# One exponential per step for both heads of a pair in a causal attention kernel

**Profile.** How to read it: one execution, slowest core, us unless ns; L and a number is a source line. 1 busy time by engine, 2 the same in 40 slices (tenths; PEclk the granted TensorE clock), 3 DMA queues, 4 the chain that set the end, 5 groups by cost and what they waited for, 6 DMA issues and landing times.

```text
span 1135.4 us, 19464 instructions
## 1 busy us (share of the span) xinstructions
PE 1029.2 (91%) x6590; PEld 612.5 (54%) x6590; DVE 768.4 (68%) x1251; ACT 613.2 (54%) x1163; POOL 641.4 (56%) x339
## 2 busy tenths in 40 slices
PE   4696699899989999999999999999999989998868
PEld 3575355555554555455546554655465545653446
DVE  8668677657766676667666766676658675756575
ACT  4755354655475537554665466545644564544644
POOL 4303156675667556846683667466846684575730
PEclk9995599999999999999999999999999999998989
DMA  8023320242024201510150106020512042200311
GB/s 245 2 75 77 90 57 1 56 112 57 1 57 112 55 0 43 123 39 17 25 141 20 35 3 145 20 53 0 141 26 55 0 117 50 56 1 0 106 44 38
DMA packets 40137, 65.19 MB, mean 57 GB/s; under 512 B 6720, under 2 KB 12064, under 8 KB 39840
## 3 DMA queue, kind: packets, MB, share of 16 engines
q1 hardware_dynamic: 40096, 64.64, 22.4%
HBM read 13.24 MB, written 1.05 MB: 13 GB/s over the span
## 4 chain that ended last, share of the span: by engine, by line
PE 69%; DVE 12%; ACT 8%; DMA 4%; issue 4%; SPq 2%; POOL 1%; ACTq 0%; DVEq 0%; POOLq 0%
PE psum L832 18%; PE psum L849 13%; PE psum L772 10%; PE psum L851 9%; ACT psum L1095 5%; DMA k_sides<-parts 4%; PE psum L759 3%; PE psum L815 3%; PE psum L698 2%; PE psum L802 2%; PE psum L788 1%; PE psum L855 1%; DVE row_max L1348 1%; DVE xn L1195 1%; ACT probs L1121 1%
## 5 line engine op out<-in xcount | busy, mean ns | idle before, releaser
L546 POOL TENSOR_TENSOR rowacc<-probs,rowacc 128x1024 f32<-128x1024 f32 (+3 forms) x264 | 522.1, 1978 | 120.2 <-ACT probs L1121 105.8
L1121 ACT ACTIVATE probs<-psum 128x512 f32<-128x512 f32 (+3 forms) x640 | 315.2, 531 | 352.8 <-PE psum L851 195.4
L1348 DVE TENSOR_REDUCE row_max<-psum 128x2 f32<-128x1024 f32 (+3 forms) x320 | 333.1, 1063 | 130.2 <-PE psum L778 70.3
L849 PE MATMUL psum<-q_sides,k_sides 128*128 128x512 f32 (+3 forms) x640 | 276.1, 432 | 13.6 <-ACT probs L1121 12.6
L832 PE MATMUL psum<-probs,latent 128*64 128x512 f32 (+3 forms) x1280 | 276.5, 554 | 0.0
L851 PE MATMUL psum<-q_sides,k_sides 128*128 128x512 f32 (+3 forms) x640 | 237.6, 371 | 0.0
L849 PEld LDWEIGHTS psum<-q_sides,k_sides 128*128 128x128 f32 x640 | 123.2, 193 | 111.4 <-ACT probs L1121 51.3
L546 POOL TENSOR_TENSOR rowacc<-probs 128x1024 f32<-128x1024 f32 x24 | 57.3, 2386 | 192.6 <-ACT probs L1121 192.6
L772 PE MATMUL psum<-k_sides,q_sides 64*128 64x512 f32 (+3 forms) x640 | 140.9, 461 | 26.9 <-DMA k_sides<-parts 16.7
L1095 ACT COPY psum<-psum 32x512 f32<-32x512 f32 x256 | 141.4, 552 | 31.6 <-PE psum L759 24.0
L832 PEld LDWEIGHTS psum<-probs,latent 128*64 128x64 f32 x1280 | 79.4, 139 | 118.6 <-issue 89.3
(11 more groups left out here) (113 smaller groups left out, 959.9 us busy)
## 6 DMA issues: line engine op xcount, KB each, us to landing
q_sides<-parts SPq DMA_DIRECT2D x64, 256.0 KB, 3.6
k_sides<-parts SPq DMA_DIRECT2D x64, 256.0 KB, 3.7
q_sides<-parts SPq DMA_DIRECT2D x64, 128.0 KB, 3.6
k_sides<-parts SPq DMA_DIRECT2D x64, 128.0 KB, 2.9
f_sb<-in_L_ffn_f_dram SPq DMA_DIRECT2D x2, 2048.0 KB, 9.1
x_sb<-in_L_attn_x_dram SPq DMA_DIRECT2D x4, 256.0 KB, 3.5
cos_sb<-in_rope_cos_dram SPq DMA_DIRECT2D x4, 256.0 KB, 4.9
sin_sb<-in_rope_sin_dram SPq DMA_DIRECT2D x4, 256.0 KB, 6.6
```

Source lines behind the costliest of these rows:

```text
L546: nc.gpsimd.tensor_tensor(acc, slot[:, :, q0:512], before, ALU.add).then_inc(acc_done, 1)
L849: nc.tensor.matmul(psum[:, h, q0:512], k_twice[:, h, keys], q_split[:, h, cols], start=True, stop=False)
L1121: nc.scalar.activation(probs[:, (UNIT_START[b] + i) % 4, h, q0:512], psum[:, h, q0:512], ACT.Exp, scale=DH ** -0.5).then_inc(exp_done, 1)
L1348: nc.vector.reduce_max(row_max[:, :, tt, blk % 2, c:c + 1], psum[:, 2 + 2 * turn:4 + 2 * turn, 0:n], AX_X).then_inc(duo_free[turn], 1)
```

**Starting point.**

- time, median of 3 runs: 1144.18 us (1139.65 to 1147.18)
- profiled execution: time, span: 1137.76 us, 1135.4 us
- TensorE (PE) busy: 1029.2 us, 91%
- VectorE (DVE) busy: 768.4 us, 68%
- GpSimd (POOL) busy: 641.4 us, 56%
- ScalarE (ACT) busy: 613.2 us, 54%
- exponentials (L1121): 640 instructions, 315.2 us
- granted TensorE clock, mean: 0.956 of full speed

**Reference program.**

```python
q = rope(einsum('bsd,qd->bsq', x, wq));  kv_latent = einsum('bsd,ld->bsl', x, w_kv_down)
k = rope(einsum('bsl,ql->bsq', kv_latent, w_k_up));  v = einsum('bsl,ql->bsq', kv_latent, w_v_up)
scores = einsum('bhsd,bhtd->bhst', q, k) / sqrt(64) + causal
out = einsum('bhst,bhtd->bhsd', softmax(scores), v)
x = x + einsum('bsq,dq->bsd', out, wo)
```

**Patch.** The exponential of a step is one instruction over both banks, 128 x 2 x n columns, and `exp_done` counts one a step. It waits for the scores of both heads, and the scores of either head wait for it. All waits on `exp_done` are counted anew.

```diff
@@ scores, TensorE
+                wait(pe, exp_done, n)
                 for h in range(2):
-                    wait(pe, exp_done, 2 * n + h - 1)
                     nc.tensor.matmul(psum[:, h, q0:512], k_twice[:, h, keys], q_split[:, h, cols],
@@ exps, ScalarE
-                for h in range(2):
-                    if h == 0:
-                        wait(act, pv_done, n - 3)
-                        if not (isinstance(n, int) and n < 4):
-                            act.wait_ge(acc_done, accs_until(p, b, i - 4))
-                    act.wait_ge(scores_ready, 2 * n + h + 1)
-                    nc.scalar.activation(probs[:, (UNIT_START[b] + i) % 4, h, q0:512], psum[:, h, q0:512],
-                                         ACT.Exp, scale=DH ** -0.5).then_inc(exp_done, 1)
+                wait(act, pv_done, n - 3)
+                if not (isinstance(n, int) and n < 4):
+                    act.wait_ge(acc_done, accs_until(p, b, i - 4))
+                act.wait_ge(scores_ready, 2 * n + 2)
+                nc.scalar.activation(probs[:, (UNIT_START[b] + i) % 4, :, q0:512], psum[:, 0:2, q0:512],
+                                     ACT.Exp, scale=DH ** -0.5).then_inc(exp_done, 1)
@@ pv on TensorE, and the same on GpSimd
-                pe.wait_ge(exp_done, 2 * (n + 1))
+                pe.wait_ge(exp_done, n + 1)
```

More of the change, by code:

```diff
@@ L449, in _ @@
             pair_moves(PAIRS - 1, True)
-            sp.wait_ge(exp_done, 2 * STEPS * PAIRS)
+            sp.wait_ge(exp_done, STEPS * PAIRS)
             load_f1()
@@ L532, in pair_steps @@
                         slot = probs[:, (UNIT_START[b] + i) % 4, :, :]
-                        pool.wait_ge(exp_done, 2 * (n + 1))
+                        pool.wait_ge(exp_done, n + 1)
                         acc = rowacc[:, b % 2, :, q0:512]
@@ L643, in dispatch @@
                     else:
-                        pe.wait_ge(exp_done, 2 * STEPS * PAIRS)
+                        pe.wait_ge(exp_done, STEPS * PAIRS)
                         if i == 3:
```

**Forecast.** TensorE, busy 91%, sets the pace. Exposed even steps cost 0.93 + 7 x 0.5 + 3 x 0.4 = 5.6 us a head pair, 45 us over eight; a quarter absorbed leaves +35 us: 1,179 us, between 1,157 and 1,200.

**Effect.** The kernel now needs 7.5% more time.

| | before | after |
|---|---|---|
| time, median | 1145.26 us (4 runs) | 1230.34 us (4 runs, 1227.46 to 1232.25) |
| ratio | | 1.0749, 95% interval 1.0704 to 1.0795 |
| profiled span | 1135.4 us | 1229.1 us |
| TensorE busy | 1029.2 us, 91% | 1068.1 us, 87% |
| ScalarE busy | 613.2 us, 54% | 584.9 us, 48% |

The change cost 85 us, about 7.5%, where 35 were forecast. ScalarE worked 28 us less (29 were forecast), and it brought nothing.

What follows compares the result with a forecast made beforehand.

Steps and rivals of the forecast that it cites:

- the right sign: Whole kernel: slower by over 1%, chance 0.87; within 1%, 0.09; faster by over 1%, 0.04.
- exposed steps: Even steps where TensorE waits for the merged exponential: 5.6 us a head pair, 45 us over eight pairs.
- the discount: Waits for DMA and VectorE that exist already absorb a quarter of the 45 us, leaving +35 us.
- An empty step: Even step with no row-max task between its scores and the next: next scores start 0.93 us later; about one a head pair.
- two hand-overs: TensorE to ScalarE and back around the merged exponential: 0.15 us, added to its about 1.0 us.
- Steps with two tasks: Even steps with two row-max tasks on TensorE before the next scores: 0.40 us later each, three a head pair.
- One task: Even steps with one short row-max task before the next scores: 0.5 us later each, seven a head pair.
- eleven exposed even steps: Count in a head pair: about one empty, seven with one short row-max task, three with two.
- two odd steps: On odd steps two steps of value products, 1.94 us, cover the exponential: nothing lost.
- The relief of ScalarE: Merging saves ScalarE 320 x 0.09 = 29 us of work, off the path.

**Why the forecast had the right sign and less than half of the size.**

**The mechanism was right, and it is the main cause.** The forecast said that the merged exponential starts after both heads' scores, that both score banks wait for its end, and that on most even steps, which have no value products, nothing else on TensorE is long enough to cover it. After the change TensorE waited 47.8 us for exponentials in the six middle head pairs, against 4.8 before. The loss came with these waits and not with the merging: with the two waits of the change but still one instruction a head, the kernel took 1224.64 us, nearly what the merged one took (1230.34); with the merged instruction on odd steps alone, where products cover it, it took 1150.76, against 1144.52 without.

**Three terms of the sum failed.** The forecast of 35 us was 45 us of exposed steps less a quarter. Estimated for the profiled executions, which lie 93.7 us apart, the steps come to some 14 us more than forecast, the discount was worth nothing (10 us), and a fall of TensorE's clock, which the forecast left out, adds up to 32 us.

**Each half of the lost overlap costs.** In an even step with no other task on TensorE (an empty one) the next scores started 1.42 us after the last ones began. With the late start alone (each head's exponential waits for both heads' scores) it is 1.88, with the shared release alone (the next scores wait for both exponentials) 1.91, with both 2.37, and 2.32 merged. Either half lays one head's exponential (0.54 us) bare. In a step with two tasks each half costs 0.04 us alone and both 0.53: the tasks cover the first half of the microsecond, and not the second.

**The sizes of single steps were close, their sum too small.** An empty step was forecast at +0.93 us and came at +0.90: the 0.15 us for the two hand-overs, which the forecast took without a row, measured 0.09 (0.04 before the exponential and 0.05 behind it), and the merged exponential 1.02 in place of 1.0. Steps with two tasks were forecast at +0.40 and came at +0.47 or +0.48. In one of the three it is VectorE that TensorE waits for, and not the exponential (up to 0.33 us, in five of the six middle pairs, before a row maximum in step 6 of unit 3). One task was taken at +0.5, by guess between the two, and came at +0.54 to +0.76. The forecast counted eleven exposed even steps in a head pair; there were thirteen, ten of them at full width and three narrow ones on the diagonal (+0.33, +0.33 and +0.49). They gave 7.3 us a head pair, not 5.6: 59 us in place of 45, if all eight pairs are like the middle six.

**The discount had no ground.** The forecast let waits for DMA and VectorE that existed already absorb a quarter, which took 45 us down to 35. One wait did absorb something: the row maximum that waits for the keys' DMA in step 5 of unit 3, 0.98 us a pair or 8 us. But two odd steps lost as much again, 0.78 and 0.43 us a pair or 9.6 us, because projection copies in ScalarE's queue keep the exponential back there until the products have ended or nearly so. The forecast had put these steps at nothing. The net discount was zero: 59 - 8 + 9.6 is some 60 us.

**The term that was missing: the clock.** The granted clock fell from 0.956 over 1135.4 us to 0.933 over 1229.1 us. Other runs agree: 0.948 to 0.956 without the change, 0.931 to 0.935 with it. Counted as full-speed time that was not granted, that is 50 us before and 82 after: up to 32 us more, if TensorE had work all that time. With the 60 us of longer steps this estimate makes 92 of the 93.7 us between the two profiled spans. The pieces at 1.2 GHz in the middle pairs lie mostly at and behind the row sums (512 matmuls of a single column), where the kernel before already had some; the last step of unit 0 with such a piece took 6.86 us in place of 5.22. The Trainium skill, page "TensorE: Matmul & The Clock Gate", section "A second HAM failure mode: psum-queue depth-cycling", tells of an engine that swings between its two clock levels when it idles briefly between groups of matmuls. This trace agrees in part: more short waits went with a lower clock, but the kernel with the same waits and two instructions kept 0.948, and the one with the late start alone, with a third of the waits (15.9 us in the middle pairs), had 0.931. What decides where the pieces fall was not settled. Some of it has nothing to do with the waits: the first score matmul came 4.9 us later after the change (138.46 against 133.59 us), behind a stretch whose program is the same and whose granted clock was 0.78 in place of 0.81 (the first 138 us).

**The relief of ScalarE was rightly called worthless, and its size was in part luck.** ScalarE was busy 28 us less, at 54% to begin with; the forecast had 29, from 0.09 us saved by each merging. With both waits but two instructions a step the exponentials kept ScalarE busy 305.9 us, against 315.2 before and 286.3 merged: the merging saved 0.06 us a step, or 20 us in all, and the other 9 came with the later start and shared release. The Trainium skill, page "Perfetto Trace Analysis", section "Optimizing Scalar/DVE Operations", says that grouping operations helps where the engine is saturated, and that where ScalarE or VectorE is not saturated but causes bubbles on other engines, breaking up instructions may let work end sooner. The trace agrees with the second: the merged exponential leaves a bubble of 1.11 us on TensorE in an empty step, where two with waits of their own left 0.22. No run here has a saturated ScalarE, so the first stays untried.

**What to carry to other kernels.**

An instruction that is merged over two buffers also merges their waits: it starts when the later one is full, and frees the earlier one late. Where each buffer exists once and the engine that fills them sets the pace, count the steps in which nothing else covers the whole instruction before counting the overhead saved; merging may be free in the covered steps alone. Discount a sum of new waits only by old waits that can be named, with the step at which each stands.

**What the runs showed of the hardware that was not expected.**

The same waits came with mean granted clocks of 0.948 (two instructions a step) and 0.933 (one), and the later start alone, with a third of the waits, with 0.931; the kernel before had 0.956. The first two amount to 14 and 32 us more of full speed not granted than before. The distance between them is more than the merging itself saves on TensorE: 13 exposed steps x 8 pairs x 0.06 us = 6 us.

One ScalarE exponential over two PSUM banks, 1,024 columns of 128 partitions, took 1.02 us; two of 512 columns took 1.08 us back to back.
